# Layer 0's second-rank one-hots made by ScalarE instead of VectorE, in a two-layer graph network on one core

## The chip, the core and the metric

One core of a Trainium2 chip runs the whole kernel. The metric is the device time of one execution in microseconds (us), median of three runs. The engines are named as in the profile: PE is TensorE's matrix product, PEld its weight load, DVE is VectorE, ACT is ScalarE, POOL is GpSimd, SP is SyncE.

## The reference

There are 12,500 nodes of 64 features and 212,500 edges sorted by destination. Two layers follow one another:

```
x1  = layernorm(x  + relu((x + segment_sum(x[src], dst)) @ W1 + b1) @ W2 + b2)
msg = gelu(concat(x1[src], edge_attr) @ W_msg + b_msg)
out = layernorm(x1 + gelu(((1 + eps) * x1 + segment_sum(msg, dst)) @ W_upd + b_upd))
```

The expensive part of both layers is `x[src]`, a row of 64 numbers for each edge, and the sum over equal destinations.

## The kernel before

The edges are cut into tiles of 128, and 8 tiles are a group: 208 groups in each layer. A half-step `j` handles two groups, 2j and 2j+1, so a layer has 104 half-steps. Each engine has its own program, written out in full in Python loops, and the engines meet only at semaphores. The order in which the calls stand in `half_step0(j)` (one such function for each engine) is thus the order of the work.

The rows of a group come in one of two ways. For all groups of the first 8 half-steps and for the first group of every later one, POOL gathers them straight from DRAM with one indirect DMA for each tile (`gather`, L651, 8 of them for a group). For the second group of every later half-step (half-steps 8 to 103, `m = j - 8`), the rows are *picked* by matrix products with one-hots. The steps of this second way are:

- *Hops.* PE spreads row numbers over a PSUM bank (`spread_row_no`, L1475), DVE makes one-hots of them (`slot_onehot`, L1109), PE multiplies these with a table (`hop`, L1493), ACT copies the product out (`stage_hops`, L753) and SP stores it. A half-step has 4, 6 or 7 hops up to half-step 95 and none after it. PE may be two hops ahead of ACT's copies.
- *Codes.* Each edge has a code that says in which of 100 bins its source row is and whether it is the first (rank 0) or second (rank 1) edge of its tile with that bin; all further ones are "listed", and POOL gathers a list of them, with two indirect DMAs for a half-step (`gather_lists`, L666). In half-steps 0 to 87, DVE and PE also make the codes and lists that are needed 16 half-steps later (`mark_bins` L1034, `take_ranks` L1041, `make_codes` with L1081, `keep_lists`, `count_ranks`, `sum_lists` L1572 and L1576).
- *Picks.* For each half of a group (number `hh`; a half-step makes 2m+1 and then 2m+2), PE spreads the codes of four tiles over one PSUM bank, `code_ps` (`spread_codes`, L1514). DVE compares them with the partition number p and with p + 100 in one instruction, which gives the one-hots of both ranks (`rank_onehots`, L1122, 100x1024). ACT then makes the one-hots of the listed edges in two instructions: the distance of the code, in absolute value (`away`, L732), and then relu(1 - distance) (L736), which is 1 where the distance is 0. PE multiplies the three one-hots with their rows (`pick_rows`, L1536 and L1540), and ACT copies the sum out (`copy_picked`, L760).

After either way PE sums the group by destination with another one-hot that DVE makes (`make_onehot` L962, `sum_rows` L1448), and DVE adds the sum to the running total (`add_group`, L976). Node work (layer norm and the rest) of a small block is spread over each two half-steps.

What waits for what around the change: ACT's `list_onehot(hh)` starts when DVE has made `rank_onehots(hh)`. `spread_codes(hh+1)` waits for both engines to have read `code_ps`. `pick_rows(hh)` waits for the one-hots of both engines. `sum_rows` of a picked group waits for `copy_picked`, and `rank_onehots(2m+1)` stands on DVE just behind `add_group` of that sum. The buffers of one-hots and rows are double.

Of the kernel before, what the change touches and what calls it, by code (L numbers as in the profile page):

```python
# [5 lines left out]
ALU = mybir.AluOpType  # L6
ACT = mybir.ActivationFunctionType
# [17 lines left out]
BINS = 100  # L25
# [14 lines left out]
def gnn_kernel(nc, x, src, dst, edge_attr, w1, b1, w2, b2, w_msg, b_msg, w_upd, b_upd, eps, out):  # L40
# [38 lines left out]
    GF = GROUP * d  # L79
# [95 lines left out]
    with ExitStack() as ctx:  # L175
        def sb(name, shape, dt=F32):
            return ctx.enter_context(nc.sbuf_tensor(name, shape, dt))

        def sem(name):
            return ctx.enter_context(nc.semaphore(name))  # L180

        def sems(name, n=SLOTS):
            return [sem(f"{name}{h}") for h in range(n)]

        iota_f = sb("iota_f", [P, BANK])
        iota_n = sb("iota_n", [P, P + 1])
        part_col = sb("part_col", [P, RANKS])
# [20 lines left out]
        shared = sb("shared", [P, 4 * NT])  # L208
# [46 lines left out]
        onehot = sb("onehot", [P, SLOTS, GROUP, WINDOW])  # L255
        pick = sb("pick", [P, SLOTS, RANKS + 1, LIST * P], BF16)
        away = sb("away", [P, LIST * P])
        slot_pick = sb("slot_pick", [ROWS, SLOTS, HOP_BINS * SLOT], BF16)
        stage = sb("stage", [P, STAGES, HF], BF16)
        x_part = stage[0:ROWS, :, :].rearrange("p s f -> p (s f)").bitcast(F32)[:, 0:X_BINS * d]  # L260
# [34 lines left out]
        def bank(k):  # L295
            return psum[:, k, :]
# [6 lines left out]
        code_ps = bank(1)  # L303
# [78 lines left out]
            return s  # L382

        L = [edge_sems(0), edge_sems(1)]
        copied = sem("picked_rows_copied")
        ea_landed, ea_t, eat_ready = sems("ea_landed"), sem("ea_transposed"), sem("eat_ready")
        edge_part, pre_ready, msg_ready = sem("edge_part_summed"), sem("pre_ready"), sem("msg_ready")

        def general_sems(n, onehot, summed, added):
            s = Names()  # L390
            s.idx, s.key = sem(f"g{n}_idx"), sem(f"g{n}_key")
            s.gathered = L[1].gathered[n]
            s.onehot, s.summed, s.added = onehot, summed, added
            return s

        G = [general_sems(0, sem("g0_onehot"), sem("g0_summed"), sem("g0_added")),
             general_sems(1, L[1].onehot_ready, L[1].summed, L[1].added)]
        g_pads, g_dst_landed, g_dst_f = sem("g_pads_set"), sem("g_dst_landed"), sem("g_dst_as_float")
# [308 lines left out]
        def _(act):  # L707
# [18 lines left out]
            def list_onehot(n, hh):  # L726

                s, b = L[n], hh % SLOTS
                act.wait_ge(s.rank_pick, hh + 1)
                if hh >= 1:  # L730
                    act.wait_ge(s.list_pick, hh)
                nc.scalar.activation(away[:, :], code_ps, ACT.Abs, bias=part_1[:, 0:1]).then_inc(s.list_away, 1)  # L732
                act.wait_ge(s.list_away, hh + 1)
                if hh >= SLOTS:
                    act.wait_ge(s.picked, hh - SLOTS + 1)
                nc.scalar.activation(pick[:, b, RANKS, :], away[:, :], ACT.Relu, bias=iota_n[:, 1:2], scale=-1.0  # L736
                                     ).then_inc(s.list_pick, 1)

# [153 lines left out]
        def _(dve):  # L892
# [224 lines left out]
            def rank_onehots(n, hh):  # L1117
                s, b = L[n], hh % SLOTS
                dve.wait_ge(s.code_spread, hh + 1)
                if hh >= SLOTS:  # L1120
                    dve.wait_ge(s.picked, hh - SLOTS + 1)
                nc.vector.tensor_tensor(  # L1122
                    pick[0:BINS, b, 0:RANKS, :],
                    code_ps[0:BINS, :].rearrange("p (a e) -> p a e", a=1).to_broadcast([BINS, RANKS, LIST * P]),
                    part_col[0:BINS, :].rearrange("p (r a) -> p r a", a=1).to_broadcast([BINS, RANKS, LIST * P]),
                    ALU.is_equal).then_inc(s.rank_pick, 1)
# [707 lines left out]
```

## Time and profile before

| | |
|---|---|
| runs | 3088.71, 3092.62, 3097.21 us; median 3092.62 us |
| profiled execution | 3087.93 us, its span 3086.1 us |
| busy, share of the span | PE 74%, PEld 67%, DVE 70%, POOL 68%, ACT 49% |
| granted TensorE clock, mean | 0.87 |
| instructions | PE 31810, DVE 4538, ACT 2925, POOL 2188 |

The share of an engine is an average over stages with different limits. A row of the timeline gives the start of an instruction in us from the span's start, its duration, and in brackets how long its engine had been idle before it and what ended that. Instructions of one engine overlap a little, so the distance between two starts is shorter than the duration.

### The profile page before, as it was taken

Reading aid. Unit: us, or ns where it says so; the run is one execution under the profiler, and the core shown is the slowest. Engines: PE = TensorE matmul, PEld = TensorE weight load, DVE = VectorE, ACT = ScalarE, POOL = GpSimd, SP = SyncE. Lnnn points to the kernel's source line nnn. Section 1 sums busy time; section 2 is a strip of 40 time slices with the busy share of each in tenths; the row PEclk is TensorE's granted clock in tenths of the full one; section 3 lists DMA queues with packets and bytes.
Section 4 is the critical chain, followed back from the end, with each engine's and each line's share of the span. In section 5 each row is a group of like instructions: output and inputs, shape, how many; then the busy total and the mean of one; then the engine's idle time right before and its main releaser. Section 6 shows DMA issues by size and latency. Waiting matters only on the chain.

```text
span 3086.1 us, 84116 instructions
## 1 busy us (share of the span) xinstructions
PE 2298.0 (74%) x31810; PEld 2061.5 (67%) x31810; DVE 2151.6 (70%) x4538; ACT 1503.8 (49%) x2925; POOL 2103.6 (68%) x2188
## 2 busy tenths in 40 slices
PE   3257777777777777777725688888888888888886
PEld 2146666666666666666624577877777777877876
DVE  7567899999889999986512366666666666666654
ACT  1023444444445444445311366666665666666654
POOL 4567777777767677777727766766676766667765
PEclk6567999999889999988756799999999999999998
DMA  3224545555445545555422476676766766667763
GB/s 102 94 73 104 124 125 123 125 123 130 120 118 128 127 120 128 123 124 141 85 91 56 109 161 156 160 165 154 164 160 155 166 153 161 158 156 164 167 149 80
DMA packets 714678, 402.70 MB, mean 130 GB/s; under 512 B 573425, under 2 KB 678589, under 8 KB 714030
## 3 DMA queue, kind: packets, MB, share of 16 engines
q1 hardware_dynamic: 644648, 319.56, 40.2%
q0 software_dynamic: 69632, 77.73, 13.5%
q8 instruction: 262, 4.29, 0.6%
q14 instruction: 136, 1.11, 0.1%
HBM read 263.09 MB, written 133.99 MB: 129 GB/s over the span
## 4 chain that ended last, share of the span: by engine, by line
PE 37%; DVE 30%; issue 12%; ACT 7%; POOL 7%; DMA 5%; DVEq 2%; SPq 0%; ACTq 0%; POOLq 0%
PE psum L1448 17%; DVE pick L1122 9%; POOL rows L651 6%; PE psum L1713 6%; DVE onehot L962 4%; DVE slot_pick L1109 3%; DVE in_list L1081 3%; PE psum L1493 3%; ACT stage L753 3%; ACT away L732 3%; PE psum L1536 2%; DMA shared<-in_edge_attr 2%; PE psum L1514 2%; DVE acc L976 2%; DVE ranks L1041 2%
## 5 line engine op out<-in xcount | busy, mean ns | idle before, releaser
L651 POOL DMA_INDIRECT rows<-in_x,src_idx x896 | 891.6, 995 | 342.7 <-issue 267.6
L651 POOL DMA_INDIRECT rows<-msg_table,src_idx x896 | 845.7, 944 | 329.2 <-issue 273.6
L753 ACT CAST stage<-psum 128x384 bf16<-128x384 f32 x1200 | 537.9, 479 | 649.0 <-PE psum L1493 639.8
L1493 PE MATMUL psum<-table,slot_pick 125*128 125x192 bf16 x2400 | 408.1, 253 | 284.1 <-ACT stage L753 149.3
L732 ACT ACTIVATE away<-psum,part 128x512 f32<-128x512 f32 x384 | 264.1, 688 | 601.7 <-DVE pick L1122 599.2
L1109 DVE TENSOR_SCALAR slot_pick<-psum,part_col 125x512 bf16<-125x512 f32 x600 | 446.1, 743 | 82.2 <-PE psum L1475 80.0
L976 DVE TENSOR_TENSOR acc<-acc,psum 64x48 f32 x832 | 164.9, 198 | 466.1 <-PE psum L1448 448.0
L1122 DVE TENSOR_TENSOR pick<-psum,part_col 100x1024 bf16<-100x1024 f32 x384 | 470.3, 1225 | 12.7 <-issue 0.5
L1536 PE MATMUL psum<-slots,pick 100*128 100x64 bf16 x9216 | 473.9, 194 | 5.7 <-issue 3.8
L1536 PEld LDWEIGHTS psum<-slots,pick 100*128 100x128 bf16 x9216 | 421.9, 99 | 10.9 <-issue 6.2
L1493 PEld LDWEIGHTS psum<-table,slot_pick 125*128 125x128 bf16 x2400 | 178.3, 100 | 341.8 <-DVE slot_pick L1109 241.7
L962 DVE TENSOR_TENSOR onehot<-psum,dst_loc 128x768 f32<-128x768 f32 x416 | 394.3, 948 | 3.0 <-issue 1.0
L1540 PE MATMUL psum<-list_rows,pick 128*128 128x64 bf16 x4608 | 393.4, 193 | 0.0
L1448 PE MATMUL psum<-onehot,shared 128*64 128x96 f32 x3322 | 382.9, 279 | 10.1 <-issue 9.3
L1448 PEld LDWEIGHTS psum<-onehot,shared 128*64 128x64 f32 x3322 | 340.8, 159 | 43.8 <-issue 33.3
L1713 PE MATMUL psum<-wedge_diag,shared 128*128 128x128 f32 x1664 | 257.1, 303 | 74.4 <-ACT shared L823 66.7
L666 POOL DMA_INDIRECT list_rows<-msg_parts,list_idx x192 | 181.0, 943 | 164.5 <-PE psum L1540 122.4
L1713 PEld LDWEIGHTS psum<-wedge_diag,shared 128*128 128x128 f32 x1664 | 222.9, 208 | 91.6 <-ACT shared L823 83.1
L736 ACT ACTIVATE pick<-away,iota_n 128x512 bf16<-128x512 f32 x384 | 277.2, 722 | 12.6
L666 POOL DMA_INDIRECT list_rows<-x_parts,list_idx x192 | 182.7, 952 | 126.4 <-PE psum L1540 75.9
L1292 DVE TENSOR_TENSOR shared<-psum,rows 128x512 f32<-128x512 f32 x112 | 77.4, 691 | 253.5 <-PE psum L1713 156.3
L1475 PE MATMUL psum<-slot_row,ident_b 100*128 100x128 bf16 x2400 | 242.5, 225 | 7.6 <-DVE slot_row L1101 7.6
(145 smaller groups left out, 3495.0 us busy)
## 6 DMA issues: line engine op xcount, KB each, us to landing
slot_rows<-stage SPq DMA_DIRECT2D x600, 192.0 KB
slots<-slot_rows SPq DMA_DIRECT2D x192, 600.0 KB
shared<-in_edge_attr SPq DMA_DIRECT2D x207, 256.0 KB
rows<-in_x,src_idx POOLq DMA_INDIRECT x896
rows<-msg_table,src_idx POOLq DMA_INDIRECT x896
x_parts<-table SPq DMA_DIRECT2D x1, 4687.5 KB
table<-msg_parts SPq DMA_DIRECT2D x1, 4687.5 KB
msg_parts<-shared SPq DMA_DIRECT2D x47, 96.0 KB
```

Source lines behind the costliest of these rows:

```text
L651: pool.indirect_dma_start(out=rows[:, h, k * d:(k + 1) * d], out_offset=None, in_=from_table, in_offset=bass.IndirectOffsetOnAxis(ap=src_i ...
L666: pool.indirect_dma_start(out=list_rows[:, e, k, :], out_offset=None, in_=from_parts, in_offset=bass.IndirectOffsetOnAxis(ap=list_idx[:, 2 ...
L732: nc.scalar.activation(away[:, :], code_ps, ACT.Abs, bias=part_1[:, 0:1]).then_inc(s.list_away, 1)
L753: nc.scalar.copy(stage[:, b, part * hop_f:(part + 1) * hop_f], hop_ps[n][at % 2]).then_inc(s.staged, 1)
L962: nc.vector.tensor_tensor(onehot[:, h, :, :], iota_ps.rearrange("p (a n) -> p a n", a=1).to_broadcast([P, GROUP, WINDOW]), dst_loc[:, g * ...
L1109: nc.vector.tensor_scalar(slot_pick[:, b, :], row_no_ps[0:ROWS, :], part_col[0:ROWS, 0:1], None, ALU.is_equal).then_inc(s.slot_pick, 1)
L1122: nc.vector.tensor_tensor(pick[0:BINS, b, 0:RANKS, :], code_ps[0:BINS, :].rearrange("p (a e) -> p a e", a=1).to_broadcast([BINS, RANKS, LI ...
L1448: last = nc.tensor.matmul(sums_ps, of_tile(k), onehot[:, g % SLOTS, k, :], start=k == 0, stop=k == k_last)
L1493: last = nc.tensor.matmul(hop_ps[n][at % 2][:, i * d3:(i + 1) * d3], slot_pick[:, chunk % SLOTS, c * SLOT:(c + 1) * SLOT], table[:, chunk ...
L1536: nc.tensor.matmul(to, pick[0:BINS, b, r, edges], slots[:, e, t * RANKS + r, k * d:(k + 1) * d], start=fresh and i == r == k == 0, stop=Fa ...
L1540: last = nc.tensor.matmul(to, pick[:, b, RANKS, edges], list_rows[:, e, hh % 2, k * d:(k + 1) * d], start=False, stop=k == PARTS - 1, skip ...
L1713: last = nc.tensor.matmul(to[:, k * P:(k + 1) * P], eat[:, h, k * P:(k + 1) * P], wedge_diag[:, :], start=alone_in_bank or k == 0, stop=al ...
```

## The change

In layer 0 only (`n == 0`), DVE's instruction compares the codes with p alone, which is half as many elements. The one-hots of rank 1 come from ACT, in the manner of the listed edges: a distance to p + 100 into `away_1` (a free part of the tile `shared`), then relu(1 - distance) into `pick[:, b, 1]`. The new instructions stand inside `list_onehot`, interleaved with the two that were there. ACT still starts behind DVE's one-hots. The semaphore that lets `spread_codes` overwrite `code_ps` and the one that lets `pick_rows` start are still raised by the last of ACT's reads and by the last of its writes. Layer 1 keeps the old instruction. Two semaphores of the fallback path, which does not run here, are now shared with others, to make room for the new one.

```diff
+        away_1 = shared[0:BINS, 4 * GF:5 * GF]
...
+        rank_away, copied = sem("rank_1_distances_made"), sem("picked_rows_copied")
...
                 act.wait_ge(s.rank_pick, hh + 1)
                 if hh >= 1:
                     act.wait_ge(s.list_pick, hh)
+                if n == 0:
+                    nc.scalar.activation(away_1[:, :], code_ps[0:BINS, :], ACT.Abs, bias=part_col[0:BINS, 1:2], scale=-1.0
+                                         ).then_inc(rank_away, 1)
                 nc.scalar.activation(away[:, :], code_ps, ACT.Abs, bias=part_1[:, 0:1]).then_inc(s.list_away, 1)
                 act.wait_ge(s.list_away, hh + 1)
                 if hh >= SLOTS:
                     act.wait_ge(s.picked, hh - SLOTS + 1)
+                if n == 0:
+                    act.wait_ge(rank_away, hh + 1)
+                    nc.scalar.activation(pick[0:BINS, b, 1, :], away_1[:, :], ACT.Relu, bias=iota_n[0:BINS, 1:2], scale=-1.0)
                 nc.scalar.activation(pick[:, b, RANKS, :], away[:, :], ACT.Relu, bias=iota_n[:, 1:2], scale=-1.0
                                      ).then_inc(s.list_pick, 1)
...
+                if n == 0:
+                    nc.vector.tensor_scalar(pick[0:BINS, b, 0, :], code_ps[0:BINS, :], part_col[0:BINS, 0:1], None,
+                                            ALU.is_equal).then_inc(s.rank_pick, 1)
+                    return
```

The program of ACT grows from 2458 to 2842 rows in the order (192 halves, two each). A piece of ACT's order in layer 0, in an even half-step that has node work, before:

```order
L732 ACTIVATE away<-psum,part 128x512
L736 ACTIVATE pick<-away,iota_n 128x512
L764 ACTIVATE hid<-psum,b_col 128x128
L753 CAST stage<-psum 128x384 x3
L732 ACTIVATE away<-psum,part 128x512
L736 ACTIVATE pick<-away,iota_n 128x512
L753 CAST stage<-psum 128x384 x2
L760 COPY picked<-psum 128x512
L753 CAST stage<-psum 128x384
```

And the same place in the changed program (its lines stand 2 to 7 further down there; `shared` is `away_1`):

```order
L734 ACTIVATE shared<-psum,part_col 100x512
L736 ACTIVATE away<-psum,part 128x512
L742 ACTIVATE pick<-shared,iota_n 100x512
L743 ACTIVATE pick<-away,iota_n 128x512
L760 CAST stage<-psum 128x384 x2
L767 COPY picked<-psum 128x512
L760 CAST stage<-psum 128x384
```

Before `hid`, two copies of hops and `picked`, ACT now has four instructions where it had two; nothing else moved.

DVE's order has as many rows as before. At the two halves of the same kind of half-step it reads, before:

```order
L976 TENSOR_TENSOR acc<-acc,psum 64x48
L1122 TENSOR_TENSOR pick<-psum,part_col 100x1024
L1109 TENSOR_SCALAR slot_pick<-psum,part_col 125x512
L962 TENSOR_TENSOR onehot<-psum,dst_loc 128x768
L1041 TENSOR_REDUCE ranks<-psum 128x4
```

and after the change:

```order
L983 TENSOR_TENSOR acc<-acc,psum 64x48
L1130 TENSOR_SCALAR pick<-psum,part_col 100x512
L1116 TENSOR_SCALAR slot_pick<-psum,part_col 125x512
L969 TENSOR_TENSOR onehot<-psum,dst_loc 128x768
L1048 TENSOR_REDUCE ranks<-psum 128x4
```

One instruction is replaced by one of half its elements, in the same place behind `acc` and ahead of the hop's one-hot.

## Rows read from the trace of the kernel before

**Rows 1.** Source line L1081: duration in ns (min/median/max), first and last start

```profile
L1081 DVE TENSOR_TENSOR in_list<-iota_n,list_at x192: 675/682/729, 68.4 to 1357.4; 128x512 bf16<-128x512 f32 x192
```

**Rows 2.** Windows: length, then busy us and instructions of each engine, PEclk, DMA

```profile
248.00:1361.00 1113.00, 842.31 (x12885) 751.68 (x12884) 1001.29 (x2378) 519.15 (x1101) 798.09 (x817) 0.90 0.50 123
1361.00:1559.00 198.00, 146.95 (x2056) 133.03 (x2054) 122.85 (x266) 81.41 (x168) 139.32 (x148) 0.84 0.46 108
839.31:842.13 2.82, 2.82 (x18) 2.59 (x18) 2.50 (x10) 0.00 (x0) 1.94 (x3) 0.50 0.25 53
852.23:853.76 1.53, 1.53 (x17) 1.41 (x18) 1.43 (x5) 0.61 (x2) 1.23 (x2) 1.00 0.56 198
```

**Rows 3.** Groups of instructions, window 500:1300: busy us, mean ns | idle before

```profile
L1122 DVE TENSOR_TENSOR pick<-psum,part_col 100x1024 bf16<-100x1024 f32 x118 | 144.5, 1225 | 3.8 <-issue 0.2
L1109 DVE TENSOR_SCALAR slot_pick<-psum,part_col 125x512 bf16<-125x512 f32 x183 | 135.8, 742 | 1.5 <-PE psum L1475 1.0
...
L736 ACT ACTIVATE pick<-away,iota_n 128x512 bf16<-128x512 f32 x117 | 84.4, 722 | 3.9
L732 ACT ACTIVATE away<-psum,part 128x512 f32<-128x512 f32 x117 | 80.4, 687 | 169.1 <-DVE pick L1122 169.1
...
L651 POOL DMA_INDIRECT rows<-in_x,src_idx x468 | 460.1, 983 | 142.6 <-issue 139.6 <-PE psum L1540 3.0
L666 POOL DMA_INDIRECT list_rows<-x_parts,list_idx x116 | 111.0, 957 | 87.1 <-PE psum L1540 58.1 <-issue 29.0
```

**Rows 4.** Timeline of DVE: start, us, line, operation [idle before it]

```profile
815.26 1.22 DVE L1122 TENSOR_TENSOR pick<-psum,part_col 100x1024 bf16<-100x1024 f32 x1
820.20 1.22 DVE L1122 TENSOR_TENSOR pick<-psum,part_col 100x1024 bf16<-100x1024 f32 x1
...
827.37 1.23 DVE L1122 TENSOR_TENSOR pick<-psum,part_col 100x1024 bf16<-100x1024 f32 x1
829.57 0.29 DVE L1154 TENSOR_TENSOR x<-v,rstd 128x128 f32<-128x128 f32 x1
...
831.99 0.41 DVE L976 TENSOR_TENSOR acc<-acc,psum 64x48 f32 x2 [0.40 <-PE psum L1448]
832.43 1.23 DVE L1122 TENSOR_TENSOR pick<-psum,part_col 100x1024 bf16<-100x1024 f32 x1
834.03 2.53 DVE L1081 TENSOR_TENSOR in_list<-iota_n,list_at 128x512 bf16<-128x512 f32 x4
...
842.78 1.23 DVE L1122 TENSOR_TENSOR pick<-psum,part_col 100x1024 bf16<-100x1024 f32 x1
847.80 0.41 DVE L976 TENSOR_TENSOR acc<-acc,psum 64x48 f32 x2 [0.55 <-PE psum L1448]
848.24 1.23 DVE L1122 TENSOR_TENSOR pick<-psum,part_col 100x1024 bf16<-100x1024 f32 x1
855.42 1.23 DVE L1122 TENSOR_TENSOR pick<-psum,part_col 100x1024 bf16<-100x1024 f32 x1
```

**Rows 5.** Timeline of PE, the same stretch

```profile
837.36 0.34 PE L1493 MATMUL psum<-table,slot_pick 125*128 125x192 bf16 x2 [3.29 <-DVE slot_pick L1109]
839.31 2.82 PE L1448 MATMUL psum<-onehot,picked 128*64 128x96 f32 x16
852.23 1.53 PE L1448 MATMUL psum<-onehot,picked 128*64 128x96 f32 x16 [0.53 <-ACT picked L760]
```

**Rows 6.** Timeline of ACT, behind the pick of 848.24

```profile
849.50 0.69 ACT L732 ACTIVATE away<-psum,part 128x512 f32<-128x512 f32 x1 [0.83 <-DVE pick L1122]
850.22 0.72 ACT L736 ACTIVATE pick<-away,iota_n 128x512 bf16<-128x512 f32 x1
850.85 0.84 ACT L753 CAST stage<-psum 128x384 bf16<-128x384 f32 x2
851.58 0.60 ACT L760 COPY picked<-psum 128x512 f32<-128x512 f32 x1
```

**Rows 7.** Group of gathers on POOL, window 1372:1498

```profile
L651 POOL DMA_INDIRECT rows<-in_x,src_idx x80 | 75.5, 944 | 24.4 <-issue 23.8 <-PE psum L1540 0.6
```

More of the change, by code:

```diff
@@ L384, in gnn_kernel @@
         L = [edge_sems(0), edge_sems(1)]
-        copied = sem("picked_rows_copied")
+        rank_away, copied = sem("rank_1_distances_made"), sem("picked_rows_copied")
         ea_landed, ea_t, eat_ready = sems("ea_landed"), sem("ea_transposed"), sem("eat_ready")
@@ L390, in general_sems @@
             s = Names()
-            s.idx, s.key = sem(f"g{n}_idx"), sem(f"g{n}_key")
+            s.idx, s.key = ((L[1].list_away, L[1].list_pick), (L[1].hop, L[1].staged))[n]
             s.gathered = L[1].gathered[n]
```

## The prediction

> **What bounds the kernel now.** The page of the profile gives no engine more than three quarters of the span, so I read it by stage. The last `in_list`, the instruction of DVE's preparation, starts at 1357.4 us [rows 1]. With it ends the stretch that matters: the 80 half-steps 8 to 87, which pick rows and prepare codes at once. The windows [rows 2] show DVE busy for 1001 of the 1113 us there, 90%. PE is busy 842, POOL 798 and ACT 519 us. That is 1113 / 80 = 13.9 us for a half-step and 27.8 us for a pair of them, odd and even (a pair, because the node work alternates); in the timeline a pair lasts from 827.37 to 855.42 [rows 4]. The next window, the last 16 half-steps of layer 0, is another regime: DVE is busy 123 of 198 us.
>
> Then I ask who waits. ACT waited 169 us for DVE's `pick` in 800 us [rows 3], and PE stands 3.29 us in front of a one-hot of DVE [rows 5]. DVE itself has next to no idle time ahead of its `pick`: 3.8 us for 118 of them. So in this stretch DVE's queue sets the pace, and what it loses in work can be won.
>
> POOL is the engine to keep an eye on, since its gaps are not free time. In 800 us it spent 460.1 + 111.0 us in DMA instructions and 139.6 + 29.0 us in the issue gaps between them, and waited only 3.0 + 58.1 us for PE [rows 3]. Its own work is 739.7 us for 58 half-steps (116 list gathers, two in each), or 12.75 us. Where the half-step is 13.9, there is about 1.1 us of room. In the last 16 half-steps the room is gone: 198 / 16 = 12.4 us is what ten gathers take, at 0.944 us and a gap of 24.4 / 80 = 0.3 us each [rows 2, 7].
>
> **What the change costs and gives.**
>
> *DVE.* A `pick` of 100x1024 lasts 1225 ns. The new one is a compare of 100x512 floats in PSUM with a column, written as bf16, and `slot_pick` is just that for 125x512: 742 ns [rows 3]. The saving is 0.48 us for each, twice in a half-step.
>
> One rule of the Trainium skill could make this larger. "VectorE: DVE Perf Modes", section "The perf-mode tier table", allows a `tensor_scalar` with a PSUM operand up to double rate. The row of `slot_pick` shows none of that here, and by the row the saving stays 0.48; at double rate an estimate from the page would take another quarter microsecond off each.
>
> *ACT.* Each half gets two more activations. From the start of `away` to that of the next is 0.72 us, from L736 to the copy behind it 0.63 us [rows 6]. The 0.72 contains the wait of the second for the first. The new ones follow one another without a new round of such a wait, so I take 0.63 for each, 1.26 us together; the bounds are 2 x 0.6 and 2 x 0.72. ACT starts 0.48 earlier, since it starts behind DVE. What stands behind `list_onehot` in its queue (the copies of hops, `hid`, `picked`) thus comes 0.78 us later. ACT's load goes from 519 / 80 = 6.5 us to about 9.1 of some 13, so it is not a bound by load. The question is which of its results is late.
>
> I go through the four halves of a pair. Call the start of a `pick` P.
>
> - *Odd half-step, first half (827.37 to 832.43).* The chain is DVE alone up to `x` at 829.57; then come PE's transpose and sum and DVE's `acc` at 831.99, which waited 0.40 us for PE [rows 4]. PE's part starts from `x`, so all of it moves. ACT is done with its four instructions by P + 0.74 + 2.6 = P + 3.3 and with two copies by P + 4.1, before anything on the chain wants them. Gain 0.48.
> - *Odd, second half (832.43 to 842.78).* DVE goes straight from `pick` to the four `in_list` at 834.03 and the hop's one-hot, and PE has waited 3.29 us for that [rows 4, 5]. ACT's copy of the picked rows, at P + 3.3 + 0.8 + 0.6 = P + 4.7, is wanted at 839.31 (P + 6.9). Gain 0.48.
> - *Even, first half (842.78 to 848.24).* Here I looked at five pairs. In two of them PE is late: `acc` at 847.80 waited 0.55 us for PE's sum, and what DVE gains is only waited for. In the others (815.26 to 820.20) DVE works without a gap. Bounds 0 and 0.48; I take the middle, 0.24.
> - *Even, second half (848.24 to 855.42).* Here ACT hurts. Behind the `pick` it made two activations, copied two hops and then the picked rows, and PE's sum of these started at 852.23, P + 3.99, after waiting 0.53 us for ACT [rows 5, 6]. With 0.78 added it starts at P + 4.77. The sum takes 1.53, and from the end of such a sum to the next `pick` it takes 0.65 us where DVE waits for it (839.31 + 2.82 to 842.78 [rows 4, 5]). The next `pick` is then at P + 6.95. It was at 7.18, and DVE's own queue would allow 6.70. Gain 0.23 where 0.48 was to be had: DVE was late at this place by just enough that ACT's delay is mostly covered.
>
> The sum is 0.48 + 0.48 + 0.24 + 0.23 = 1.43 us for a pair, 57 us for 40 pairs. POOL's room is 61.1 us in 800, which is 85 us over the 1113; 57 fits. In the last 16 half-steps POOL sets the pace with 12.4 us, DVE and ACT have slack, and both edits cost and bring nothing. Layer 1 has its old instructions, and starts earlier by what layer 0 has won. Against the profiled execution's 3087.9 us this makes 3031 us; it lay 4.7 us below the median of the runs, so I name 3092.6 - 57 = 3035 us.
>
> **The rivals.**
>
> *ACT costs more than I reckon.* If ACT's delay takes the whole gain of both halves of even half-steps (hops are late too: PE can be only two ahead of the copies), what is left is 2 x 0.48 x 40 = 38 us: 3054 us. For it speaks that PE already waits for ACT there; against it, that the gain remains even with the full 0.78 us.
>
> *The clock rises.* In each pair PE stands still for about 3 us in front of DVE's `in_list`, and the 16 products behind it took 2.82 us at a granted clock of 0.50, against 1.53 us at 1.00 elsewhere [rows 2, 5]; these are its levels of 1.2 and 2.4 GHz. DVE reaches that one-hot 0.48 us earlier. If the lower level stayed away, another 1.29 us for a pair could be won; POOL's room then decides and gives 85 us in all: 3008 us. Against it: the standstill gets shorter by a sixth only.
>
> *The clock falls once more.* PE's wait for `picked` in the even half-step grows from 0.53 to about 1.3 us. If the clock then falls there, its sum takes 1.29 us more, and 1.43 - 1.29 leaves 0.14 us for a pair, 6 us: 3087 us, no difference that a measurement would see (9 us, 0.3%, is about the least that it could). If the following sum suffers as well (2.58 us), the kernel is slower by 1.15 us for a pair, 46 us: 3139 us. This is the case on the other side. It decides from 1.43 us of added PE time in a pair on. Against it: 1.3 us is less than the 3.29 us after which the clock is seen low, and PE is in general less idle after the change.
>
> *POOL is hampered.* The new instruction of DVE is of the same kind as `slot_pick`. If such an instruction kept POOL from its work, two of 0.74 us would bring POOL to 12.75 + 1.48 = 14.2 us, above the 13.9 of now: 80 x 0.3 = 27 us slower, 3120 us. Against it: with 2 to 4 `slot_pick` in each half-step a gather takes 983 ns on average, against 944 ns later in the layer, where `slot_pick` runs out [rows 3, 7], and POOL keeps 1.1 us of room.
>
> The Trainium skill has the mechanism: "SBUF — State Buffer", section "Who interferes with whom", says that a `tensor_scalar` may enter a two-port mode and lock GpSimd out, while a DVE instruction with one SBUF input at most, outside those modes, does not. By that page the new one, with its input in PSUM, would not, and the rows do not show it either.
>
> **How the numbers follow.** My forecast of 3035 us gets 0.53; its own range is 3020 to 3045, from the bounds of the even halves (0 and 0.48 each) and a few us of scatter in the runs. ACT costing more gets 0.18, the rising clock 0.12, the clock that falls once more 0.07 without a difference and 0.06 slower, and POOL 0.04. A range of 3005 to 3066 us holds the first three, 0.83. Faster by more than 0.3% is 0.83, within it 0.07, slower 0.10.
>
> **What would show it.** DVE's `pick` in layer 0 at 0.74 us. ACT's four instructions in about 2.6 us from the first start to the copy. DVE busy time 92 us less (192 x 0.48), ACT's more by 2 x 192 x 0.7 = 270 us. The pair of half-steps at about 26.4 us, with layer 0's last `copy_picked` about 57 us earlier, and the way from there to the end as long as before. PE's wait for `picked` rising towards 1.3 us in even half-steps; POOL's wait for PE falling from 61 us in 800 to some 20. I would be wrong if POOL's wait were gone and its gathers longer, if the granted clock of the stretch left 0.90 by more than 0.02, or if PE's hops were found waiting for ACT's copies in every half-step.

## The result, and the profile after

The changed kernel takes 3039.3 us (median of four runs, 3034.5 to 3043.7) where before took 3093.7 in the same comparison: a ratio of 0.983, 95% interval 0.981 to 0.985, or 54 us less. Compared once more later, on another occasion, the ratio was 0.985 (0.981 to 0.988). The forecast was 3035 us.

The page of the profile, busy time of each engine in the changed kernel:

```profile
span 3038.3 us, 84502 instructions
PE 2294.3 (76%) x31810; PEld 2067.1 (68%) x31810; DVE 2070.8 (68%) x4538; ACT 1722.9 (57%) x3309; POOL 2100.5 (69%) x2188
```

Against the page of before DVE has 81 us less, ACT 219 us more. The groups of instructions of the changed kernel in the window 500:1300 answer to [rows 3] (busy us, mean ns | idle time before them):

```profile
L652 POOL DMA_INDIRECT rows<-in_x,src_idx x485 | 475.9, 981 | 147.8 <-issue 142.9 <-PE psum L1551 4.9
L1504 PE MATMUL psum<-table,slot_pick 125*128 125x192 bf16 x758 | 132.5, 258 | 107.8 <-ACT stage L760 60.6 <-DVE slot_pick L1116 46.6
L667 POOL DMA_INDIRECT list_rows<-x_parts,list_idx x122 | 115.7, 948 | 61.8 <-issue 31.1 <-PE psum L1551 30.7
L1130 DVE TENSOR_SCALAR pick<-psum,part_col 100x512 bf16<-100x512 f32 x121 | 90.9, 751 | 4.0 <-issue 0.2
L742 ACT ACTIVATE pick<-shared,iota_n 100x512 bf16<-100x512 f32 x121 | 87.3, 722 | 3.9
L734 ACT ACTIVATE shared<-psum,part_col 100x512 f32<-100x512 f32 x121 | 83.2, 687 | 42.9 <-DVE pick L1130 40.3 <-issue 2.2
```

The new instructions cost what the rows of before said: DVE's 751 ns, ACT's 687 and 722. There are 122 list gathers where there were 116, so 61 half-steps in 800 us in place of 58. DVE still has next to no idle time ahead of its `pick`, 4.0 us for 121 of them. POOL's waits for PE went from 61 to 36 us. What is new is in the second row: ahead of the hops PE waits 61 us for ACT's copies. The list of PE's waits of the kernel before (us in total, times, longest) has 18 us for it in the same window:

```profile
PE psum L1493 <- ACT stage L753: 18.1, 21, 1.4
```

Two rows of each trace tell how the gain is spread. They give the first and last start of ACT's copy of picked rows, before and changed; the last one is the end of layer 0's picks:

```profile
L760 ACT COPY picked<-psum x96: 565/597/600, 272.7 to 1556.5; 128x512 f32<-128x512 f32 x96
```

```profile
L767 ACT COPY picked<-psum x96: 561/593/597, 276.0 to 1518.7; 128x512 f32<-128x512 f32 x96
```

In these two executions layer 0 is 38 us shorter, and the rest, which is the same program, takes 1529.6 and 1519.6 us. I come back to those 10 us below. Windows of the changed kernel (length, busy us of PE, PEld, DVE, ACT and POOL, granted clock, DMA), over the stretch up to its last `in_list` and over one sum of picked rows:

```profile
248.00:1323.00 1075.00, 852.73 (x12850) 769.89 (x12848) 932.73 (x2371) 702.42 (x1422) 791.83 (x815) 0.88 0.52 127
809.59:812.10 2.51, 2.51 (x17) 2.29 (x18) 1.67 (x4) 0.53 (x2) 1.90 (x3) 0.57 0.67 162
```

PE is busy 10 us longer than in [rows 2] for the same products in the stretch, and the mean clock is 0.88 where it was 0.90. A second execution of the unedited kernel before, taken later, has more PE time than the changed one and a clock between the two, so a difference of this size between single executions proves nothing yet:

```profile
248.00:1376.00 1128.00, 862.84 (x12857) 769.12 (x12855) 999.76 (x2371) 519.28 (x1101) 796.25 (x814) 0.89 0.49 121
```

This is an even half-step in which the clock was low; first PE, then ACT, then DVE of the changed kernel:

```profile
808.82 0.33 PE L1504 MATMUL psum<-table,slot_pick 125*128 125x192 bf16 x2 [1.78 <-ACT stage L760]
809.59 2.51 PE L1459 MATMUL psum<-onehot,picked 128*64 128x96 f32 x16 [0.22 <-ACT picked L767]
```

```profile
805.68 0.69 ACT L734 ACTIVATE shared<-psum,part_col 100x512 f32<-100x512 f32 x1 [0.31 <-DVE pick L1130]
806.27 0.68 ACT L736 ACTIVATE away<-psum,part 128x512 f32<-128x512 f32 x1
806.98 0.72 ACT L742 ACTIVATE pick<-shared,iota_n 100x512 bf16<-100x512 f32 x1
807.61 0.71 ACT L743 ACTIVATE pick<-away,iota_n 128x512 bf16<-128x512 f32 x1
808.22 0.84 ACT L760 CAST stage<-psum 128x384 bf16<-128x384 f32 x2
808.95 0.59 ACT L767 COPY picked<-psum 128x512 f32<-128x512 f32 x1
```

```profile
804.90 0.75 DVE L1130 TENSOR_SCALAR pick<-psum,part_col 100x512 bf16<-100x512 f32 x1
812.25 0.41 DVE L983 TENSOR_TENSOR acc<-acc,psum 64x48 f32 x2 [0.99 <-PE psum L1459]
812.69 0.75 DVE L1130 TENSOR_SCALAR pick<-psum,part_col 100x512 bf16<-100x512 f32 x1
```

ACT's four activations take 2.54 us from the first start to the first copy. PE stands 1.78 us for the hop's copy, its sum then runs mostly at the lower clock (0.57 on average, 2.51 us in place of 1.53), and DVE waits 0.99 us. From `pick` to `pick` it takes 7.79 us here; it was 7.18 [rows 4]. Such pairs are the exception. In this execution the sum at this place is slow in 6 pairs of 39, and in 28 of them the distance is 6.82 us. There PE waits for the same two copies, and its sum runs at the full clock, as one pair later:

```profile
834.92 0.34 PE L1504 MATMUL psum<-table,slot_pick 125*128 125x192 bf16 x2 [1.06 <-ACT stage L760]
835.78 1.53 PE L1459 MATMUL psum<-onehot,picked 128*64 128x96 f32 x16 [0.52 <-ACT picked L767]
```

The following table is worked out from DVE's timelines: the mean distance between the starts of successive `pick`s, over 39 pairs of half-steps from the first to the last `in_list` of the stretch. "Odd" and "even" name the half-step, 1 and 2 the half whose `pick` begins the distance. The versions below the first four rows are those of the experiments that follow.

| us | odd 1 | odd 2 | even 1 | even 2 | pair |
|---|---|---|---|---|---|
| before | 5.62 | 9.95 | 4.68 | 7.18 | 27.4 |
| before, second execution | 6.03 | 9.85 | 4.80 | 7.18 | 27.9 |
| changed | 4.89 | 9.63 | 4.96 | 6.98 | 26.5 |
| changed, second execution | 4.92 | 9.75 | 4.85 | 6.95 | 26.5 |
| DVE's part alone | 5.27 | 9.66 | 4.79 | 6.72 | 26.4 |
| ACT's part alone | 5.36 | 10.43 | 4.80 | 7.77 | 28.4 |
| change in first halves only | 4.94 | 10.54 | 4.69 | 7.18 | 27.4 |
| change in second halves only | 5.46 | 9.92 | 5.07 | 6.87 | 27.3 |
| copies of hops first | 4.99 | 9.57 | 4.63 | 7.83 | 27.0 |
| late | 4.97 | 9.64 | 4.77 | 6.72 | 26.1 |
| filled | 5.00 | 9.08 | 4.30 | 7.38 | 25.8 |
| late and filled | 5.42 | 9.03 | 4.43 | 6.80 | 25.7 |
| before, filled | 5.83 | 9.50 | 4.70 | 7.18 | 27.2 |
| DVE's part alone, filled | 5.58 | 9.01 | 4.49 | 6.73 | 25.8 |

Each distance holds one of PE's sums, of gathered rows in the first halves and of picked rows in the second. The next table counts, of 39 each, how many of these sums were slow, that is, ran at a granted clock below 0.9 on average. A sum takes 1.53 us at the full clock and up to 2.8 at the low one. The last column is the mean time of the four sums of a pair together.

| slow sums of 39 | odd 1 | odd 2 | even 1 | even 2 | four sums, us |
|---|---|---|---|---|---|
| before | 9 | 35 | 0 | 0 | 7.4 |
| before, second execution | 21 | 31 | 0 | 0 | 7.7 |
| changed | 1 | 39 | 1 | 6 | 7.6 |
| changed, second execution | 1 | 39 | 0 | 6 | 7.5 |
| DVE's part alone | 15 | 36 | 0 | 0 | 7.7 |
| ACT's part alone | 0 | 39 | 0 | 19 | 7.9 |
| change in first halves only | 3 | 38 | 0 | 0 | 7.5 |
| change in second halves only | 4 | 38 | 0 | 3 | 7.6 |
| copies of hops first | 1 | 36 | 0 | 22 | 7.8 |
| late | 2 | 38 | 0 | 0 | 7.4 |
| filled | 0 | 12 | 0 | 17 | 6.8 |
| late and filled | 8 | 14 | 1 | 0 | 6.6 |
| before, filled | 16 | 21 | 0 | 0 | 7.2 |
| DVE's part alone, filled | 14 | 16 | 0 | 0 | 6.8 |

The change thus turned nearly all sums of odd 2 slow and nearly all of odd 1 fast, and made some of even 2 slow. The four sums of a pair together take 7.5 to 7.6 us with it, which lies between the 7.4 and 7.7 us of the two executions of before.

### The profile page after: what moved, and what is told of

Same layout as the page of the kernel before. It is cut to its first block, busy times and chain, and to the rows that moved or that the text cites. A ratio compares the mean times of both kernels' runs of the same rounds, so it can differ in the third digit from the quotient of the medians.

```text
span 3038.3 us, 84502 instructions
## 1 busy us (share of the span) xinstructions
PE 2294.3 (76%) x31810; PEld 2067.1 (68%) x31810; DVE 2070.8 (68%) x4538; ACT 1722.9 (57%) x3309; POOL 2100.5 (69%) x2188
## 4 chain that ended last, share of the span: by engine, by line
PE 42%; DVE 22%; ACT 12%; issue 12%; POOL 7%; DMA 4%; DVEq 1%; SPq 0%; ACTq 0%; POOLq 0%
PE psum L1459 19%; POOL rows L652 7%; PE psum L1724 6%; DVE pick L1133 4%; PE psum L1504 4%; ACT stage L760 3%; ACT away L736 3%; DVE pick L1130 3%; DVE in_list L1088 3%; PE psum L1547 3%; DMA shared<-in_edge_attr 2%; PE psum L1525 2%; DVE onehot L969 2%; DVE slot_pick L1116 2%; PE psum L1486 2%
## 5 line engine op out<-in xcount | busy, mean ns | idle before, releaser
L1459 PE MATMUL psum<-onehot,shared 128*64 128x96 f32 x3322 | 375.2, 275 | 9.3 <-issue 8.5
L1459 PEld LDWEIGHTS psum<-onehot,shared 128*64 128x64 f32 x3322 | 334.4, 157 | 43.3 <-issue 32.8
L1551 PEld LDWEIGHTS psum<-list_rows,pick 128*128 128x128 bf16 x4608 | 248.6, 99 | 0.0
```

What stands on the lines that cost most here:

```text
L1459: last = nc.tensor.matmul(sums_ps, of_tile(k), onehot[:, g % SLOTS, k, :], start=k == 0, stop=k == k_last)
L1551: last = nc.tensor.matmul(to, pick[:, b, RANKS, edges], list_rows[:, e, hh % 2, k * d:(k + 1) * d], start=False, stop=k == PARTS - 1, skip ...
```

## The experiments

### Each engine's part by itself

**DVE's part alone.** DVE makes the first rank, and the rank-1 one-hots are set to zero once and never made, so the rows of rank 1 are left out of the sums.

```diff
+            nc.vector.memset(pick[0:BINS, :, 1, :], 0.0)
...
-                    nc.scalar.activation(away_1[:, :], code_ps[0:BINS, :], ACT.Abs, bias=part_col[0:BINS, 1:2], scale=-1.0
-                                         ).then_inc(rank_away, 1)
...
-                    nc.scalar.activation(pick[0:BINS, b, 1, :], away_1[:, :], ACT.Relu, bias=iota_n[0:BINS, 1:2], scale=-1.0)
```

> Only DVE's half of the change: DVE makes the rank-0 one-hots alone, and nothing makes those of rank 1 (they stay zero, so the rows of rank 1 are left out of the sum; all products are still made). If ACT's two extra activations are what cost the missing gain, this is faster than the changed kernel (3039 us): 0.48 us in three and a half of four halves of a pair is 67 us, so about 3025 us, and PE's waits for ACT's copies stay at the 18 us in 500:1300 of before. If POOL's room or DVE's own saving is what limits, it is no faster than the changed kernel: 3035 to 3042 us.

Measured: 3039.5 us against 3085.1, ratio 0.985 (0.982 to 0.987), which is the ratio of the whole change. Its windows and its waits in 500:1300:

```profile
248.00:1321.00 1073.00, 867.84 (x12842) 779.16 (x12839) 928.41 (x2369) 520.09 (x1100) 790.94 (x814) 0.87 0.52 127
```

```profile
POOL list_rows L667 <- PE psum L1546: 37.7, 25, 2.2
PE psum L1499 <- ACT stage L754: 10.3, 19, 0.6
```

PE hardly waits for ACT's copies now (10 us), and still nothing is won over the changed kernel. So my first theory, by which ACT's two activations took the missing gain, is wrong by this run, and so is the rival that named POOL, which still waits 38 us for PE. ACT's delay does have a price, and the tables show where it is made good: without it "even 2" is 0.2 to 0.3 us shorter than in the changed kernel (6.72), and "odd 1" is 0.3 to 0.4 us longer (5.27), with a slow sum in 15 pairs instead of 1. That made the clock the suspect: 0.87, with PE busy 868 us where the first execution of before has 842. Against the second execution, with 863 us, only 5 us are left, so this window alone does not show that the change lowered the clock.

**ACT's part alone.** DVE keeps its old instruction; ACT's second new activation writes to a spare tile.

```diff
+        spare_1 = shared[0:BINS, 5 * GF:5 * GF + GF // 2].bitcast(BF16)
...
-                    nc.scalar.activation(pick[0:BINS, b, 1, :], away_1[:, :], ACT.Relu, bias=iota_n[0:BINS, 1:2], scale=-1.0)
+                    nc.scalar.activation(spare_1, away_1[:, :], ACT.Relu, bias=iota_n[0:BINS, 1:2], scale=-1.0)
...
-                if n == 0:
-                    nc.vector.tensor_scalar(pick[0:BINS, b, 0, :], code_ps[0:BINS, :], part_col[0:BINS, 0:1], None,
-                                            ALU.is_equal).then_inc(s.rank_pick, 1)
-                    return
```

> Only ACT's half of the change: DVE keeps its instruction for both ranks, and ACT makes the two extra activations all the same, the second into a spare tile. If ACT's delay of 1.26 us reaches PE through the copies of hops in even half-steps, this is slower than before by 10 to 30 us (3103 to 3124 us), and PE waits for ACT's copies more than twice as long as before. If ACT's extra work is hidden, it stays at 3094 us.

Measured: 3127.8 us against 3085.1, ratio 1.012 (1.009 to 1.016): 38 us slower by the ratio and 43 by the medians, more than I expected. Its windows and two of its waits:

```profile
248.00:1395.00 1147.00, 882.22 (x12851) 792.67 (x12850) 1006.73 (x2370) 703.13 (x1421) 794.71 (x816) 0.86 0.48 119
```

```profile
POOL list_rows L668 <- PE psum L1548: 86.9, 31, 4.7
PE psum L1501 <- ACT stage L761: 66.0, 48, 2.6
```

The delay does its harm where I had looked for it, behind the second half of the even half-step (7.18 to 7.77 us), and again in the stretch behind `in_list` (9.95 to 10.43), where I had said it would not matter. Little of this is the queue alone: in 20 of 39 pairs "even 2" is 7.3 us, 0.12 more than before, and in the other 19, where the sum is slow, it is up to 8.6. In "odd 2" the sum is slow in all 39. So most of the harm of ACT's part goes with PE's low clock. Beside a DVE that comes 0.48 us earlier ACT's work costs nothing measurable in the time of the whole kernel. The parts do not add up: -46 and +38 against -54 for both.

**First halves only, second halves only.** The three conditions `n == 0` of the change get `and hh % 2 == 1`, or `== 0`, and ACT's wait for its own distances counts `hh // 2 + 1`. One of the three:

```diff
-                if n == 0:
+                if n == 0 and hh % 2 == 1:
```

> The change for the first half of each half-step only (2m+1); the second half (2m+2) as before. By my sum for the halves it gains 0.48 + 0.24 us for a pair, 29 us: 3065 us. If the extra ACT work does harm only behind the second half of an even half-step, this gives more than half of the 54 us of the whole change, and PE's waits for ACT's copies stay near those of before. If the harm is spread evenly, it gives 27 us or less and the waits rise.

> The change for the second half of each half-step only (2m+2); the first half as before. By my sum it gains 0.48 + 0.23 us for a pair, 28 us: 3065 us. If the harm sits behind the second half of the even half-step, the gain is that of the odd half-steps alone or less, 10 to 22 us (3072 to 3084 us), and PE's waits for ACT's copies rise as in the changed kernel (60 us in 500:1300).

Measured: 3069.0 us, ratio 0.994 (0.992 to 0.996), and 3078.9 us, ratio 0.997 (0.995 to 0.999). That is 19 and 10 us; I had 29 from my sum for the first, and the range of 10 to 22 for the second holds. Together they bring 28 us where the whole brings 48 to 54. These gains are worked out from the ratios; the medians give 16 and 6. In the profiled execution of the first, the distance "odd 1" is at least 0.7 us shorter than before, and "odd 2" 0.6 to 0.7 us longer, with 38 slow sums of 39. In that of the second, "odd 2" has 38 as well and gains nothing from the 0.48 us that DVE saves in it. The window of the first:

```profile
248.00:1358.00 1110.00, 870.13 (x12854) 780.01 (x12852) 969.59 (x2371) 611.22 (x1261) 803.84 (x815) 0.87 0.49 123
```

DVE has 32 us less to do than before (1001 [rows 2]), and PE is busy 870 us, where the two executions of before have 842 and 863.

### The clock as the suspect

**Filled.** The second theory: DVE's saving shortens the half-step only where PE is not at its lower clock; behind the standstill for `in_list` it is, and there PE sets the pace. I gave PE ten products (128x400) to do in that standstill, in each odd half-step. They write a region of PSUM that nobody reads at that time.

```diff
+                if second and not first:
+                    pe.wait_ge(code_step, 5 * un + 2)
+                    for k in range(FILL):
+                        nc.tensor.matmul(rank_ps, rank_b[:, :],
+                                         in_bin[:, 0:LIST, :].rearrange("p t b -> p (t b)"),
+                                         start=True, stop=True)
                 do_hops(0, j, 7)
```

> The changed kernel with ten idle-time products on PE in each odd half-step of layer 0: they are issued where PE would stand still for DVE's one-hots (ahead of the hop of turn 7), write a bank region that nobody reads then, and wait for two of DVE's small instructions only. The result is unchanged. Theory A (the missing 20 us are the granted clock: PE's stretch behind its 2.8 us standstill runs at 0.50, the sum of the picked rows in 2.6 to 2.8 us instead of 1.53, and this comes earlier or oftener once DVE is quicker): the low-clock time in layer 0 falls well below 262 us and the kernel gets faster than the changed one by 15 to 50 us, 0.97 to 0.98 of before or less. Theory B (POOL's room or plain queueing on PE): no faster than the changed kernel, or slower, since PE has more to do.

Measured: 3018.4 us against 3088.8, ratio 0.976 (0.972 to 0.981), so by the ratios about 20 us less than the changed kernel. The two intervals meet at 0.981; the traces agree, with layer 0's last copy at 1492.9 us against 1518.7 and 1516.4. The window of the stretch, and PE's timeline at one filling:

```profile
248.00:1295.00 1047.00, 867.22 (x13256) 750.66 (x13253) 930.89 (x2371) 702.28 (x1422) 792.48 (x815) 0.94 0.53 130
```

```profile
828.85 1.85 PE L1681 MATMUL psum<-in_bin,rank_b 128*128 128x400 bf16 x10
831.11 0.34 PE L1505 MATMUL psum<-table,slot_pick 125*128 125x192 bf16 x2 [0.40 <-ACT stage L761]
```

The clock is 0.94 in place of 0.88 with more work on PE, and the stretch is 28 us shorter. The distance "odd 2", which holds the standstill and the sum behind it, went from 9.7 to 9.1 us, and its sum is slow in 12 pairs of 39, where it was slow in all. The Trainium skill, "TensorE: Matmul & The Clock Gate", section "HAM oscillation — how this bites in real kernels", describes a kernel whose waits between bursts of products throttle the engine again and again. The trace agrees in kind, though the waits there are for DMA: with this wait filled the granted clock is 0.94 in place of 0.88. In "even 2" there are more slow sums than without the filling, 17 against 6, and it lasts 7.38 us.

**Before, filled.** The same edit in the kernel before.

> The kernel before with the same ten products in each odd half-step. By theory A the clock behind the 3.3 us standstill stays up here too and the kernel is faster than before by 15 to 40 us (0.987 to 0.995). By theory B it is the same or slower. The difference to the changed kernel with the products says what the change is worth when the clock is held up: 57 us by my sum.

Measured: 3071.6 us against 3088.8, ratio 0.994 (0.991 to 0.996). So theory A holds for the kernel before as well. With the filling in both, the change is worth 1.7% or 53 us by the runs, and 56 us by the last copy of picked rows:

```profile
L761 ACT COPY picked<-psum x96: 565/597/598, 278.0 to 1548.7; 128x512 f32<-128x512 f32 x96
```

```profile
L768 ACT COPY picked<-psum x96: 562/594/597, 277.2 to 1492.9; 128x512 f32<-128x512 f32 x96
```

My sum of queues gave 57. But without the filling the change is worth 54 and, compared again, 52 us. The filling gives 17 us to the kernel before and some 20 to the changed one, so the low clock at this place is a cost that both bear nearly alike, and the runs do not show that it took part of the change's gain. The 20 us that I had set out to explain were missing in the first pair of traces (38 of 57), not in the runs.

**DVE's part alone, filled.** Both edits together, with the rows of rank 1 left out again.

> DVE's half of the change alone (rank-1 one-hots left at zero, as before), with the ten products. With the clock held up, ACT's extra work should show its price: my sum of 1.43 us for a pair has 0.25 us of ACT in it, 10 us, so this is some 10 us quicker than the changed kernel with the products (0.976) and about equal to the late version with them (0.973). If ACT's work is free, it is equal to the former.

Measured: 3018.5 us against 3088.2, ratio 0.980 (0.976 to 0.983), no better than the filled changed kernel. The trace says the same, 1489.9 us at the last copy against 1492.9. I had expected 10 us of ACT's price to show, and it did not. "Even 2" is 0.65 us shorter than in the filled changed kernel (6.73 against 7.38), and "odd 1" 0.58 us longer (5.58 against 5.00), with 14 slow sums instead of none. It is what the unfilled run of DVE's part showed. Why the slow sums turn up in "odd 1" then, no run tells; the late version below has a short "even 2" with only 2 of them.

### ACT's order

**Late.** The changed kernel, with `list_onehot(2m+2)` behind everything that ACT has to copy in that half-step.

```diff
-                stage_hops(0, j, 4)
-                if 0 <= m + 1 < n_e:
-                    list_onehot(0, 2 * m + 2)
-                for k in (5, 6):
+                for k in (4, 5, 6):
                     stage_hops(0, j, k)
                 if m >= 0:
                     copy_picked(m)
                 stage_hops(0, j, 7)
+                if 0 <= m + 1 < n_e:
+                    list_onehot(0, 2 * m + 2)
```

> The changed kernel with ACT's list_onehot(2m+2) of layer 0 moved behind the copies of hops and of the picked rows of its half-step, so that its four activations delay neither. If the two extra activations still cost something in the changed kernel (PE's waits for ACT's copies rose from 18 to 61 us in 500:1300), those waits fall to under 15 us, and it is faster than the changed kernel by up to 20 us (0.976 to 0.983 of before). If ACT's delay is only waited through where PE would otherwise wait for DVE, as the run with DVE's part alone suggests (0.985), it gains less than 8 us.

Measured: 3026.9 us against 3088.8, ratio 0.980 (0.975 to 0.984), which by the runs alone does not stand clear of the changed kernel's 0.983. Its trace shows where it moved:

```profile
PE psum L1458 <- ACT picked L767: 6.3, 16, 0.4
PE psum L1503 <- ACT stage L760: 1.1, 3, 0.4
```

PE's waits for ACT's hop copies fell from 61 to 1 us in 500:1300, "even 2" to DVE's own queue, 6.72 (I had 6.70), and layer 0's last copy came at 1500.8 us, 18 us before that of the changed kernel.

**Copies of hops first.** `list_onehot(2m+2)` between the two copies of hops and the copy of the picked rows.

> The changed kernel with ACT's list_onehot(2m+2) behind the two copies of hops of its half-step, but still ahead of the copy of the picked rows. It tells which of the delayed copies costs: if it is the hops (PE can be only two ahead), PE's waits for them go and the time is that of the late version (0.980); if it is the copy of the picked rows, PE waits for that instead, 1 us and more in each half-step, and the time is that of the changed kernel (0.983) or worse.

Measured: 3062.7 us against 3088.2, ratio 0.993 (0.991 to 0.996), clearly worse than the changed kernel.

```profile
PE psum L1458 <- ACT picked L767: 64.4, 29, 2.5
PE psum L1503 <- ACT stage L760: 2.5, 8, 0.4
```

PE's wait changed its name, from the copy of the hop to that of the picked rows (29 waits of 2.2 us), and "even 2" is 7.83 us. So the copy of the picked rows is the one that the chain needs; the wait for the hop in the changed kernel stood only in front of it. This order is worse than the change's own because ACT's four activations now stand behind a hop that PE has yet to make. One case, behind the `pick` of 814.52 us:

```profile
815.94 0.48 ACT L760 CAST stage<-psum 128x384 bf16<-128x384 f32 x1 [0.44 <-PE psum L1503]
816.32 0.69 ACT L734 ACTIVATE shared<-psum,part_col 100x512 f32<-100x512 f32 x1
818.86 0.56 ACT L767 COPY picked<-psum 128x512 f32<-128x512 f32 x1
```

On average of 39 pairs the first activation starts 2.04 us behind the `pick`, where it is 0.80 us in the changed kernel, and the copy of the picked rows at 4.58 us against 4.07. That is 0.5 us of the 0.85 by which "even 2" is longer. The rest goes with PE's clock: its sum is slow in 22 pairs of 39 instead of 6, behind a wait of 2.2 us in one piece instead of 1.78 and 0.22.

**Late and filled.**

> Both edits, the late list_onehot and the ten products. By theory A the two add up, as both keep PE from standing still: 0.96 to 0.975 of before, where POOL's room (85 us) would stop it at 0.972. By theory B no faster than the better of the two.

Measured: 3006.4 us against 3088.8, ratio 0.973 (0.969 to 0.977). This beats both kernels, the changed one by about 1%. Its window, and what limits it:

```profile
248.00:1289.00 1041.00, 864.21 (x13240) 740.86 (x13239) 924.19 (x2368) 713.96 (x1420) 793.03 (x812) 0.95 0.53 131
```

```profile
L653 POOL DMA_INDIRECT rows<-in_x,src_idx x500 | 490.5, 981 | 152.4 <-issue 147.5 <-PE psum L1551 4.9
L668 POOL DMA_INDIRECT list_rows<-x_parts,list_idx x124 | 120.1, 968 | 38.3 <-issue 37.5 <-PE psum L1551 0.8
```

POOL waits 6 us for PE in 800. Its room is used up: a half-step is 25.7 / 2 = 12.8 us, and POOL's own work was 12.75.

### Both kernels once more

**Changed, again; before, again.** No edit in either.

> The changed kernel once more, unedited. Its first profiled execution was 38 us quicker than before in layer 0 up to the last copy of picked rows (1556.5 to 1518.7 us) and 10 us quicker in layer 1, whose program is the same. If those 10 us are the scatter of single executions, layer 1 lasts 1515 to 1533 us again without following the change, and the ratio comes out at 0.983 to 0.988. If the change helps layer 1, layer 1 lasts less than in the kernel before, run beside it, by 10 us again.

> The kernel before, unedited: what the comparison makes of no change (0.997 to 1.003), and a second trace of it. Last copy of picked rows at 1550 to 1558 us, layer 1 within 1515 to 1533 us.

Measured: 3036.2 us, ratio 0.985 (0.981 to 0.988); and 3092.4 us, ratio 1.001 (0.999 to 1.004). The copies of picked rows in the two traces, before and changed:

```profile
L760 ACT COPY picked<-psum x96: 564/597/598, 273.5 to 1572.0; 128x512 f32<-128x512 f32 x96
```

```profile
L767 ACT COPY picked<-psum x96: 561/593/597, 275.2 to 1516.4; 128x512 f32<-128x512 f32 x96
```

Layer 0 of before ended 15 us later than the first time, above what I expected, that of the changed kernel 2 us earlier. The reason stands in ACT's timeline of before: eight half-steps in a row take 109.2 us in one spell and 112.6 us in another, and one execution has more of the second kind than another (the changed kernel: mostly 105 to 106 us). They differ in "odd 1", whose sum is slow in 9 pairs of 39 in the first execution and in 21 in the second. Over two executions each, layer 0 is 47 us shorter. What follows it took 1528.1 and 1529.6 us in the kernel before, 1519.6 and 1525.7 in the changed one, and 1513.6 to 1532.8 in ten executions of the other versions, all with the same program there. The forecast's 57 us were for layer 0 alone; the 54 that the runs show may have some us of layer 1 in them that are scatter.

PE's sums in the window 500:1300, first execution of before, second of before, and first of changed (busy us, mean ns | idle time before them):

```profile
L1448 PE MATMUL psum<-onehot,picked 128*64 128x96 f32 x928 | 117.7, 296 | 11.0 <-ACT picked L760 11.0
L1448 PE MATMUL psum<-onehot,rows 128*64 128x96 f32 x944 | 98.7, 263 | 5.6 <-issue 5.3
```

```profile
L1448 PE MATMUL psum<-onehot,picked 128*64 128x96 f32 x928 | 117.1, 295 | 10.7 <-ACT picked L760 10.7
L1448 PE MATMUL psum<-onehot,rows 128*64 128x96 f32 x912 | 103.4, 276 | 5.1 <-issue 5.1
```

```profile
L1459 PE MATMUL psum<-onehot,picked 128*64 128x96 f32 x966 | 135.5, 316 | 11.2 <-ACT picked L767 11.2
L1459 PE MATMUL psum<-onehot,rows 128*64 128x96 f32 x960 | 92.2, 249 | 0.7 <-issue 0.5
```

The same product takes longer in the sum of the picked rows and shorter in that of the gathered ones, so the low clock moved from one to the other. The second execution of the changed kernel has 315 and 249 ns.

## Why the prediction was right

*What bounds.* Right. DVE's queue sets the pace of the 80 half-steps, and a shorter `pick` is time won: DVE's part alone gives the whole gain (0.985). It was incomplete in that PE's clock is a second hand on the pace, which I had put among the rivals.

*DVE, 0.48 us.* Right: 751 ns, a saving of 0.47, and no double rate. From the `pick` of "odd 2" to the `in_list` behind it DVE takes 1.12 us where it took 1.60. Its busy time fell by 81 us, less than the 92 named; no run shows why.

*ACT, 1.26 us more.* A little high: four activations take 2.54 us, where the two of before took 1.35 [rows 6], so 1.19 us more. By the busy time, in which overlapping instructions count once, it is 219 us and not 270.

*The four halves.* The sum was 1.43 us for a pair; measured are 0.95 against the first execution of before and 1.40 against the second. The parts stand in the table:

- "Odd 1", -0.48 forecast: -0.7 and -1.1. It gains more than DVE's saving, since PE's sum in it is rarely slow (1 of 39, where it was 9 and 21). No term of my sum had this.
- "Odd 2", -0.48 forecast: -0.1 to -0.3. Here a step of the forecast failed. I said that all of DVE's gain ahead of `in_list` gets through. It does up to `in_list`; behind it comes PE's sum, now slow in every pair, 2.77 us on average where it was 2.51 and 2.46. With the standstill filled the gain is 0.4 us where before is filled as well (9.50 to 9.08).
- "Even 1", -0.24 forecast: +0.05 to +0.3, so this step failed too. The middle between 0 and 0.48 had no ground but five pairs. DVE gained nothing here and stood idle 0.8 to 0.9 us in the changed kernel, where it was 0.25 to 0.36; PE came late out of the stretch before.
- "Even 2", -0.23 forecast: -0.20 and -0.23. The mechanism is right, its size is not: in 28 of 39 pairs the gain is 0.36, to 6.82 us. There PE's sum starts 4.70 us behind the `pick` (I had 4.77) and the next `pick` comes 0.58 us behind its end (I had 0.65). So ACT's delay takes 0.12 us of the gain and not 0.25. That the mean came out as forecast is due to the 6 slow sums, which I had not reckoned with here. The late version, at 6.72, is free of both.

*Where the wait would show.* Wrong by name: I expected PE's wait for `picked` to grow to 1.3 us. It stayed at 0.2 to 0.5, and the wait stands one instruction ahead, at the hop (1.06 or 1.8 us). The delay on the chain was the same. One of my signs of being wrong, hops waiting for ACT's copies in every half-step, thus came true for the even ones, and there it meant the same delay. POOL's wait fell to 36 us and not to some 20.

*The rivals.* ACT costing more: no, by the run of DVE's part alone. The clock falling once more: in part. It fell behind ACT's delay in 6 pairs of 39, and the mean of the stretch was 0.88 in both executions of the changed kernel, against 0.90 and 0.89, at the bound that I had named. How little was missing for more is shown by ACT's part alone (19 of 39) and by the copies of hops first (22 of 39, 0.993). The clock rising came true only when it was made to. POOL hampered: no, a gather takes 981 ns where it took 983; its price was misreckoned besides, since 80 x 0.3 is 24 us and not 27. POOL's room, 85 us over the stretch: late and filled is 72 us shorter up to the last copy than the first execution of before and 88 us shorter than the second, and POOL's waits for PE are all but gone.

*Why the sum came out all the same.* In part by luck. The bound and DVE's 0.48 us were right, and the size of the whole follows from them. But of the four halves one gained 0.2 to 0.7 us more than forecast, and two gained 0.7 us less between them. The same holds for the two filled kernels, whose 56 us against 57 are made of -0.83, -0.42, -0.40 and +0.20 us. The four sums of a pair take about the same time before and after, 7.4 and 7.7 us against 7.6 and 7.5, and that the clock would come out even was not in my sum. The 38 us of the first pair of traces came mostly from a quick execution of before: against the second one it is 56.

## What to carry to other kernels

Moving work from the engine that sets the pace to one with idle time costs what it delays in that engine's queue, so order the queue first: put the moved work behind the copies that the chain is waiting for. The parts of such an exchange must be tried together, since one by itself may be a loss of the same size as the other's gain. Where TensorE stands still for 2 to 3 us in every round, look at its granted clock behind the standstill; a few products with no use, issued where it would stand anyway, were worth some 20 us here. And before a missing gain is explained from one pair of traces, take a second trace of the kernel before: here the two differ by 15 us in layer 0.

## What the runs showed of the hardware

- Ten more products for each pair of half-steps on PE, 400 in all, made the changed kernel some 20 us and the kernel before 17 us faster. In the stretch of the changed kernel the granted clock went from 0.88 to 0.94, and the slow sums behind the standstill from 39 of 39 to 12.
- Where the low clock falls in a round depends on delays below 1 us. The change made the sum of "odd 1" fast in 38 pairs of 39 and that of "odd 2" slow in all. Where ACT's copy of the picked rows came 0.5 us later, the sum of "even 2" was slow in 22 pairs instead of 6. No rule for this was worked out.
- The kernel before has two rhythms in layer 0, 109.2 and 112.6 us for eight half-steps, with nothing changed between them, and moves from one to the other within an execution.
